# Second-layer rows split before they are turned, and turned by DMA transposes instead of TensorE

## The chip, the cores and the metric

One core of a Trainium2 chip runs the whole kernel. The metric is the device time of one launch in microseconds, the median of a few runs. Engines are TensorE (PE in the rows; PEld is its weight load), VectorE (DVE), ScalarE (ACT), GpSimd (POOL) and SyncE (SP), which issues most DMAs.

## The reference

Two pre-normalized graph layers on x (2048 nodes, 256 features) with a sparse 0/1 adjacency. The first is a mix of a graph attention and a graph convolution, with gates. The second, which the change touches, is an attention inside 32 groups of 64 nodes:

```python
h = relu(layernorm(x))
x = x + L0(h, adj, adj, ...)
h = relu(layernorm(x))
query, key, value = h @ Wq.T + bq, h @ Wk.T + bk, h @ Wv.T + bv
a = where(mask, query @ key.T * scale, 0.0)
scores = (a + adj + adj) * where(mask, 1.0, -1e6)
x = x + (softmax(scores) * mask) @ value
```

Nodes outside a row's group (mask 0) still count in the softmax's maximum and denominator; the kernel adds their share through row_b, outer_part and row_sums below.

## The kernel before

Nodes are on the partitions in 16 tiles of 128; the second layer goes through them in 8 pairs (NQ = 8, p = 0 to 7). Every float32 factor of a product is split into a high and a low float16 part, and a product is three matmuls (high x high, high x low, low x high). The high part is a ScalarE copy, the low part a subtraction on VectorE or GpSimd.

The first layer's attention runs in NC = 4 stages of 512 target nodes (k), each over 8 pairs of source tiles (q). For each step ScalarE makes exponentials (raw) and their high part (high), VectorE masks them (mask) and makes the low part (low), and TensorE multiplies (attend). After a stage, its four tiles become the new x (keep_a, mix, tanh_mix, add_only), VectorE takes mean and variance (new_moments), GpSimd raises the variance to the power -1/2 (inv_new_deviation) and VectorE makes the bias (shifts). Stages 0 to 2 are done early; rows 12 and 13, then 14 and 15, come out after the last stage (LAST = 3).

In the second layer, a pair p goes through these steps, each on one engine:

- normalize(p), ScalarE: two activations (line 810) write the normalized rows h1 in float32.
- turn_h1(p), TensorE: four 128x128 float32 transposes into a PSUM bank (line 1136). h1T_high(p), ScalarE (816), and h1T_low(p), VectorE (1863), take them out as float16 parts.
- keys(p), TensorE: twelve matmuls with the joint query-key weight (1013, into bank_l). keys_high (823, ScalarE) and keys_low (1870, VectorE) split the result.
- values(p, n), TensorE: six matmuls for each of two tiles (1013, into bank_b). keep_values (1882 and 1884, VectorE), values_high (829, ScalarE) and values_low (593, GpSimd) follow.
- scores(p), TensorE (1176, 1178, 1182); maxima(p), VectorE (1891); the row bias row_b, on VectorE (1898) for p = 0, 5, 6, 7 and on GpSimd (row_bias, 600) for p = 1 to 4.
- exponents(p, n), ScalarE (836), with a small exponential (841) for the outer part, which outer_part (605, GpSimd) prepares. row_sums(p), GpSimd (611, 614, 616), adds the denominators.
- turn_p(p), TensorE (1189), pT_high (846, ScalarE), pT_low (1903, VectorE), gather(p), TensorE (1225), results(p), VectorE (1928, 1933), store, SP (452).

Every engine works off its own instructions strictly in the order in which they are written, with waits on semaphores; there is no planner. That order is written by hand, and the change edits it. In the steady loop TensorE does, for p = 4 to 6: turn_h1(p + 1), keys(p), values(p, 0), turn_p(p - 3), values(p, 1), scores(p - 1), gather(p - 3). gather(p) waits for pT_low(p), for values_low(p) and for results(p - 1), which frees its bank.

The h1, h1T16, gT16 and prob buffers lie in the half of adjt that the stage k = 2 used, so nothing of them is written before that stage's masks and sums are done.

Of the kernel before, what the change touches and what calls it, by code (L numbers as in the profile page):

```python
# [2116 lines left out]
```

## Time and profile before

| what | us |
|---|---|
| median of 3 runs | 233.04 |
| lowest and highest run | 232.83 and 234.08 |
| the profiled execution, first to last instruction (span) | 231.0 |
| TensorE busy in the span | 222.2 |
| VectorE busy | 183.1 |
| ScalarE busy | 160.1 |
| GpSimd busy | 61.9 |

The profile covers one execution and gives its time as the span; the device time of a run holds the span and what lies before its first and after its last instruction. A matmul's row is longer than its share of a sequence, since matmuls overlap: two neighbouring starts tell what one costs.

### The profile page before, as it was taken

The page shows a single profiled execution, that of the slowest core. Times are in us where ns is not written, and L with a number is a line of the kernel's source. Part 1 is how long each engine was busy: PE and PEld are TensorE (multiplying, and loading weights), DVE is VectorE, ACT ScalarE, POOL GpSimd, SP SyncE. Part 2 cuts the span into 40 slices and gives each one's busy share as a digit, 9 for nine tenths or more (in the row PEclk, how much of TensorE's full clock was granted, in tenths as well). Part 3 has the DMA queues.
Part 4 walks back from the last instruction along what each step waited for, and adds up shares of the span by engine and source line. Part 5 has one row for each costly group of instructions (what it writes and reads, how often), then busy time and mean ns, then how long its engine had stood idle before and what let it go on. Part 6 is the DMA issues. An engine that isn't in the chain of part 4 may idle for free. (4 is left out here: it accounts for less than half of the span.)

```text
span 231.0 us, 5379 instructions
## 1 busy us (share of the span) xinstructions
PE 222.2 (96%) x2042; PEld 194.5 (84%) x2042; DVE 183.1 (79%) x452; ACT 160.1 (69%) x308; POOL 61.9 (27%) x115
## 2 busy tenths in 40 slices
PE   7899999999999999999999999999999999999971
PEld 6788888888888888888888888888888889999951
DVE  2589778899995967599984499987699949997783
ACT  3768835899966764995651794666995855888760
POOL 4525860000034000001910001730012043576540
PEclk9799999999999999999999999999999999999999
DMA  6999399007989100752400000000000000012123
GB/s 186 359 374 386 113 332 387 15 0 248 285 316 386 44 3 0 259 177 111 173 12 4 0 0 4 1 3 0 3 0 0 3 0 4 0 50 79 48 72 128
DMA packets 20092, 26.34 MB, mean 114 GB/s; under 512 B 1889, under 2 KB 11873, under 8 KB 20065
## 3 DMA queue, kind: packets, MB, share of 16 engines
q1 hardware_dynamic: 19376, 25.71, 32.2%
q8 instruction: 17, 0.28, 0.5%
q10 hardware_dynamic: 688, 0.27, 0.4%
q14 instruction: 11, 0.08, 0.1%
HBM read 23.88 MB, written 2.10 MB: 112 GB/s over the span
## 5 line engine op out<-in xcount | busy, mean ns | idle before, releaser
L1091 PE MATMUL bank_a<-hd,e_hi 128*128 128x257 f16 x256 | 70.3, 274 | 0.0
L1089 PE MATMUL bank_a<-hd,e_hi 128*128 128x257 f16 x256 | 69.7, 272 | 0.0
L1093 PE MATMUL bank_a<-hd,e_lo 128*128 128x257 f16 x256 | 69.4, 271 | 0.0
L1065 PE MATMUL bank_b<-hb,adjt 128*128 128x259 f16 (+1 forms) x512 | 66.5, 273 | 0.2 <-DVE xb L1661 0.2
L1065 PEld LDWEIGHTS bank_b<-hb,adjt 128*128 128x128 bf16 x512 | 49.3, 97 | 7.5 <-DVE xb L1661 0.5
L704 ACT ACTIVATE e_hi<-e_slot 128x1024 f16<-128x1024 f32 x32 | 33.6, 1051 | 26.7 <-PE bank_a L1093 15.6
L1669 DVE SCALAR_TENSOR_TENSOR e_slot<-e_slot,adjt 128x1024 f32<-128x1024 f32 x32 | 39.0, 1219 | 9.0 <-ACT e_slot L697 9.0
L1675 DVE SCALAR_TENSOR_TENSOR e_lo<-e_slot,e_hi 128x1024 f16<-128x1024 f32 x32 | 39.0, 1219 | 7.3 <-ACT e_hi L704 7.2
L697 ACT ACTIVATE e_slot<-s_row,nbias 128x512 f32<-128x512 f32 x64 | 42.3, 709 | 0.2
L570 POOL TENSOR_TENSOR rs_all<-veb,half_neg 128x2 f32<-128x2 f32 x8 | 6.6, 823 | 88.2 <-DVE veb L1848 88.2
L1089 PEld LDWEIGHTS bank_a<-hd,e_hi 128*128 128x128 f16 x256 | 24.7, 96 | 4.0
L1093 PEld LDWEIGHTS bank_a<-hd,e_lo 128*128 128x128 f16 x256 | 25.2, 98 | 3.3
L1091 PEld LDWEIGHTS bank_a<-hd,e_hi 128*128 128x128 f16 x256 | 24.6, 96 | 3.3
L786 ACT ACTIVATE xa<-bank_a,ga 128x256 f32<-128x256 f32 x16 | 6.4, 474 | 10.1 <-DVE ga L1820 10.1
L593 POOL TENSOR_TENSOR adjt<-adjt 128x512 f16<-128x512 f32 x8 | 9.3, 1158 | 14.0 <-ACT adjt L829 14.0
L1013 PE MATMUL bank_b<-w_v,adjt 128*128 128x257 f16 x96 | 12.7, 273 | 0.0
L1013 PE MATMUL bank_a<-wb,x_all 128*128 128x262 f16 x96 | 11.9, 274 | 0.0
L1013 PE MATMUL bank_l<-adjt,w_qk 128*128 128x256 f16 x96 | 11.8, 273 | 0.0
L1013 PE MATMUL bank_a<-wsa,x_all 128*128 128x256 f16 x96 | 11.6, 272 | 0.0
L1870 DVE SCALAR_TENSOR_TENSOR adjt<-bank_l,u_s,adjt 128x256 f16<-128x256 f32 x16 | 7.0, 479 | 5.8 <-ACT adjt L823 5.8
L565 POOL TENSOR_TENSOR ninv<-nsq,half_neg 128x4 f32<-128x4 f32 x1 | 1.9, 1939 | 35.0 <-DVE nsq L1735 35.0
L1013 PEld LDWEIGHTS bank_a<-wb,x_all 128*128 128x128 f16 x96 | 9.2, 98 | 1.5 <-DVE norm_sq L1596 0.2
(238 smaller groups left out, 380.8 us busy)
## 6 DMA issues: line engine op xcount, KB each, us to landing
adjt<-in_adj_t SPq DMA_DIRECT2D x16, 1024.0 KB, 9.1
x_all<-in_x SPq DMA_DIRECT2D x4, 512.0 KB, 5.3
out<-adjt SPq DMA_DIRECT2D x16, 128.0 KB, 1.9
adjt<-in_x SPq DMA_DIRECT2D x3, 512.0 KB, 7.4
diag<-in_adj SPq DMA_DIRECT2D x16, 64.0 KB, 3.6
adjt<-in_x SPq DMA_DIRECT2D x2, 256.0 KB, 3.7
e_slot<-in_L_gnn_W_gcnb ACTq DMA_DIRECT2D x1, 256.0 KB, 4.0
e_slot<-in_W_saT SPq DMA_DIRECT2D x1, 256.0 KB, 4.8
```

Of the source, the lines that this page charges most:

```text
L570: eng.tensor_tensor(rs_all[:, first:last], veb[:, r0:r1], half_neg[:, 0:r1 - r0], ALU.pow) \
L593: eng.tensor_tensor(v16[:, p % 4, :, 1, :], v32[:, p % 2, :, :], v16[:, p % 4, :, 0, :], ALU.subtract) \
L697: ins = eng.activation(slot_words(g)[:, n * CW:(n + 1) * CW], s_row[:, k * CW:(k + 1) * CW], ACT.Exp, scale=SLOPE - 1.0, bias=nbias[:, j:j ...
L704: eng.activation(high_words(g), slot_words(g), ACT.Copy, scale=E_SCALE).then_inc(hi_ready, 1)
L1013: mm = eng.matmul(bank, left(kk, a), right(kk, b), start=(kk == 0 and a + b == 0), stop=(kk == KT - 1 and a == 1))
L1065: eng.matmul(B[:, r % 2, 0:cols], adjt_block(k, j, r), hb16[:, j, part, 0:cols], start=(j == 0 and part == 0), stop=(j == NT - 1 and part ...
L1089: eng.matmul(A[:, r, 0:D + 1], high, hd16[:, j, 0, 0:D + 1], start=(j == 0), stop=False, skip_group_check=True)
L1091: eng.matmul(A[:, r, 0:D + 1], high, hd16[:, j, 1, 0:D + 1], start=False, stop=False, skip_group_check=True)
L1093: mm = eng.matmul(A[:, r, 0:D + 1], low, hd16[:, j, 0, 0:D + 1], start=False, stop=(j == NT - 1), skip_group_check=True)
L1669: eng.scalar_tensor_tensor(out=slot_words(g), in0=slot_words(g), scalar=1.0, in1=adjt_words(k, 2 * q, 0, PW), op0=ALU.min, op1=ALU.mult) \
L1675: eng.scalar_tensor_tensor(out=low_words(g), in0=slot_words(g), scalar=E_SCALE, in1=high_words(g), op0=ALU.mult, op1=ALU.subtract) \
L1870: eng.scalar_tensor_tensor(out=gT16[:, p % 3, c, 1, :], in0=KEYS[:, c * 2 * P:(c + 1) * 2 * P], scalar=u_s[:, c:c + 1], in1=gT16[:, p % 3, ...
```

## The change

The normalized rows are split in their own layout and only then turned. normalize writes each tile twice, as float32 into h1 and as float16 into the high half of h1n16, both with two buffers (ROWS = 2); h1_low(p), new on GpSimd, subtracts the two into the low half. Two DMA transposes for each pair, issued on SP, turn 128 rows of 512 float16 each into h1T16, which now has a place for all eight pairs. turn_h1 on TensorE, h1T_high on ScalarE and h1T_low on VectorE go. normalize(p) waits for h1_low and the transposes of pair p - 2, whose buffers it takes; keys and values wait for the transposes. Keys alternate between two PSUM banks, one of which turn_h1 had used. The factor H1_SCALE comes into the rows through the variance. row_bias leaves GpSimd: VectorE makes the row bias for every p. Pair 6 is normalized one tile at a time right after keys_high(3) and after exponents(1), pair 7 in the loop's first round; GpSimd's order is edited to fit.

```diff
 room = adjt[:, 0:CHUNK]
-h1 = room[:, 0:4096].rearrange("p (a t d) -> p a t d", a=8, t=2)
-h1T16 = room[:, 4096:6144].bitcast(F16).rearrange("p (a k s n) -> p a k s n", a=4, k=KT, s=2)
+h1 = room[:, 0:1024].rearrange("p (a t d) -> p a t d", a=2, t=2)
+h1n16 = room[:, 1024:2048].bitcast(F16).rearrange("p (a t s d) -> p a t s d", a=ROWS, t=2, s=2)
+h1n16_rows = room[:, 1024:2048].bitcast(F16).rearrange("p (a t c) -> p a t c", a=ROWS, t=2)
+h1T16 = room[:, 2048:6144].bitcast(F16).rearrange("p (a s k n) -> p a s k n", a=NQ, s=2, k=KT)
+h1T16_blocks = room[:, 2048:6144].bitcast(F16).rearrange("p (a c n) -> p a c n", a=NQ, c=2 * KT)
 gT16 = room[:, 6144:7680].bitcast(F16).rearrange("p (a k s n) -> p a k s n", a=3, k=KT, s=2)
...
-TURN, KEYS, VALUES = L[:, 0, :], L[:, 1, :], B[:, :, :]
+VALUES = B[:, :, :]
 b_norm = L[:, 0, 0:4]
+def keys_bank(p):
+    return L[:, p % 2, :]
+def turned(p):
+    return 16 * 2 * (p // ROWS + 1)
...
+    def turn_h1(p):
+        eng.wait_ge(h1_lo_made, p + 1)
+        for n in range(2):
+            eng.dma_start_transpose(h1T16_blocks[:, p, :, n * P:(n + 1) * P],
+                                    h1n16_rows[:, p % ROWS, n, :]).then_inc(h1_turned[p % ROWS], 16)
+    for p in range(NQ):
+        turn_h1(p)
     for i in range(NT):
...
+    def h1_low(p):
+        eng.wait_ge(h1_ready, 4 * p + 4)
+        eng.tensor_tensor(h1n16[:, p % ROWS, :, 1, :], h1[:, p % 2, :, :], h1n16[:, p % ROWS, :, 0, :],
+                          ALU.subtract).then_inc(h1_lo_made, 1)
...
-    def row_bias(p):
-        eng.wait_ge(mw_ready, p + 1)
-        eng.wait_ge(lift_ready, p + 1)
-        for c in range(2 * p, 2 * p + 2):
-            op = eng.tensor_scalar(row_b[:, c:c + 1], neg_mw[:, c:c + 1], s_post[:, 0:1], lift[:, c:c + 1], ALU.mult, ALU.min)
-        op.then_inc(row_b_ready, 1)
...
     outside(0)
     for k in range(1, NC):
+        if k == LAST:
+            h1_low(0)
+            h1_low(1)
+            h1_low(2)
         inv_new_deviation(CT * k - CT, CT * k - 2)
+        if k == LAST:
+            h1_low(3)
         inv_new_deviation(CT * k - 2, CT * k)
         if k < LAST:
             outside(k)
     eng.wait_ge(scale_1_made, SCALES)
+    h1_low(4)
+    h1_low(5)
     values_low(0)
     outside(LAST)
     values_low(1)
     inv_new_deviation(CT * LAST, CT * LAST + 2)
     outer_part(0)
-    row_bias(1)
     outer_part(1)
+    h1_low(NQ - 2)
     eng.wait_ge(x1_ready, NT)
     values_low(2)
+    inv_new_deviation(CT * LAST + 2, NT)
     row_sums(0)
     for p in range(4, NQ - 1):
-        row_bias(p - 2)
         outer_part(p - 2)
         values_low(p - 1)
         if p == 4:
-            inv_new_deviation(CT * LAST + 2, NT)
+            h1_low(NQ - 1)
         row_sums(p - 3)
     values_low(NQ - 2)
     outer_part(NQ - 3)
...
-    def normalize(p):
+    def normalize_tile(p, n):
+        i = 2 * p + n
         eng.wait_ge(nb_ready, 2 * p + 2)
...
             eng.wait_ge(b_summed, CT * LAST)
-        for n in range(2):
-            i = 2 * p + n
-            eng.activation(h1[:, p, n, :], x1_all[:, i * D:(i + 1) * D], ACT.Relu,
+        wait(eng, h1_lo_made, p - 1)
+        if p >= ROWS:
+            eng.wait_ge(h1_turned[p % ROWS], turned(p - ROWS))
+        for into in (h1[:, p % 2, n, :], h1n16[:, p % ROWS, n, 0, :]):
+            eng.activation(into, x1_all[:, i * D:(i + 1) * D], ACT.Relu,
                            scale=rs_all[:, i:i + 1], bias=nb_all[:, i:i + 1]).then_inc(h1_ready, 1)
-    def h1T_high(p):
-        eng.wait_ge(h1_turned, p + 1)
-        wait(eng, s_summed, p - 3)
-        eng.activation(h1T16[:, p % 4, :, 0, :], TURN.rearrange("p (k n) -> p k n", k=KT), ACT.Copy,
-                       scale=H1_SCALE).then_inc(h1T_hi_made, 1)
+    def normalize(p):
+        normalize_tile(p, 0)
+        normalize_tile(p, 1)
...
         for c in range(KT):
-            eng.activation(gT16[:, p % 3, c, 0, :], KEYS[:, c * 2 * P:(c + 1) * 2 * P], ACT.Identity,
+            eng.activation(gT16[:, p % 3, c, 0, :], keys_bank(p)[:, c * 2 * P:(c + 1) * 2 * P], ACT.Identity,
                            bias=u_s[:, c:c + 1]).then_inc(g_hi_made, 1)
...
                     normalize(2)
                 if q == 2:
                     normalize(3)
-                if q == 3:
-                    h1T_high(0)
                 if q == 4:
                     normalize(4)
                 if q == 5:
                     keys_high(0)
-                    h1T_high(1)
+                    normalize(5)
                 if q == 6:
-                    normalize(5)
                     values_high(0)
                     keys_high(1)
     keep_a(LAST, 0, 2)
-    h1T_high(2)
     tanh_mix(LAST, 0, 2)
     values_high(1)
     keys_high(2)
     keep_a(LAST, 2, CT)
-    h1T_high(3)
     tanh_mix(LAST, 2, CT)
-    h1T_high(4)
     exponents(0, 0)
     exponents(0, 1)
     keys_high(3)
+    normalize_tile(NQ - 2, 0)
     pT_high(0)
     values_high(2)
     exponents(1, 0)
     exponents(1, 1)
+    normalize_tile(NQ - 2, 1)
     for p in range(4, NQ - 1):
         values_high(p - 1)
-        h1T_high(p + 1)
         exponents(p - 2, 0)
         keys_high(p)
         pT_high(p - 3)
+        if p == 4:
+            normalize_tile(NQ - 1, 0)
         exponents(p - 2, 1)
-        if p in (4, 5):
-            normalize(p + 2)
+        if p == 4:
+            normalize_tile(NQ - 1, 1)
     values_high(NQ - 2)
     exponents(NQ - 3, 0)
     pT_high(NQ - 4)
...
-    def turn_h1(p):
-        eng.wait_ge(h1_ready, 2 * p + 2)
+    def keys(p):
         if p == 0:
             eng.wait_ge(z_kept, NC)
-        wait(eng, h1T_lo_made, p)
+            eng.wait_ge(w_1_lo_made, 4)
+        eng.wait_ge(h1_turned[p % ROWS], turned(p))
+        wait(eng, g_lo_made, KT * (p - 1))
         for c in range(KT):
-            for n in range(2):
-                mm = eng.transpose(TURN[:, (2 * c + n) * P:(2 * c + n + 1) * P],
-                                   h1[:, p, n, c * P:(c + 1) * P], ident[:, :])
-        mm.then_inc(h1_turned, 1)
-    def keys(p):
-        if p == 0:
-            eng.wait_ge(w_1_lo_made, 4)
-        eng.wait_ge(h1T_lo_made, p + 1)
-        wait(eng, g_lo_made, KT * p)
-        for c in range(KT):
-            mm = three_products(KEYS[:, c * 2 * P:(c + 1) * 2 * P],
+            mm = three_products(keys_bank(p)[:, c * 2 * P:(c + 1) * 2 * P],
                                 lambda kk, part: w_qk16[:, kk, part, c * P:(c + 1) * P],
-                                lambda kk, part: h1T16[:, p % 4, kk, part, :])
+                                lambda kk, part: h1T16[:, p, part, kk, :])
         mm.then_inc(g_summed, 1)
...
-        if n == 0:
-            eng.wait_ge(h1T_lo_made, NQ)
-        else:
-            eng.wait_ge(g_lo_made, KT * NQ)
+        eng.wait_ge(g_lo_made, KT * (NQ - 1 + n))
         eng.transpose(last_turned(n), prob[:, p % 2, n * P:(n + 1) * P], ident[:, :]).then_inc(p_turned, 1)
...
     values(1, 1)
-    turn_h1(2)
     for j in range(NT - 4, NT):
...
     values(2, 1)
-    turn_h1(3)
     scores(0)
...
     for p in range(3, NQ - 1):
-        turn_h1(p + 1)
         keys(p)
...
         eng.wait_ge(mvb_ready, last)
-        eng.tensor_scalar(veb[:, r0:r1], mvb[:, r0:r1, 1], LN_EPS, None, ALU.add).then_inc(ve_ready, n)
+        eng.tensor_scalar(veb[:, r0:r1], mvb[:, r0:r1, 1], LN_EPS, 1.0 / H1_SCALE ** 2, ALU.add, ALU.mult) \
+           .then_inc(ve_ready, n)
...
                           AX, ALU.max, negate=True).then_inc(mw_ready, 1)
-        if 1 <= p < ROWS_ON_POOL:
-            return
         eng.wait_ge(mw_ready, p + 1)
         eng.wait_ge(lift_ready, p + 1)
-        wait(eng, row_b_ready, p)
         eng.scalar_tensor_tensor(out=row_b[:, own], in0=neg_mw[:, own], scalar=s_post[:, 0:1],
...
     shifts(NT - 4, NT - 2)
-    h1T_low(3)
     maxima(0)
...
     maxima(1)
-    h1T_low(4)
     add_only(LAST, 2, CT)
...
         results(p - 4)
-        h1T_low(p + 1)
+        if p == 4:
+            shifts(NT - 2, NT)
         keys_low(p)
...
         keep_values(p)
-        if p == 4:
-            shifts(NT - 2, NT)
     maxima(NQ - 3)
```

## Rows read from the trace of the kernel before

**Rows 1.** The page, busy time of each engine, its share of the span, instructions.
```profile
PE 222.2 (96%) x2042; PEld 194.5 (84%) x2042; DVE 183.1 (79%) x452; ACT 160.1 (69%) x308; POOL 61.9 (27%) x115
```

**Rows 2.** Windows, steady loop of the second layer: busy by engine, granted clock, DMA.
```profile
core 0: us, PE busy (x) PEld busy (x) DVE busy (x) ACT busy (x) POOL busy (x), PEclk, DMA share, GB/s
200.00:210.00 10.00, 10.00 (x110) 9.12 (x109) 8.99 (x28) 8.95 (x28) 7.85 (x19) 1.00 0.15 48
```

**Rows 3.** Timeline of TensorE: start, us, engine, line, operation, output and inputs.
```profile
211.29 0.60 PE L1136 MATMUL bank_l<-ident,adjt 128*128 128x128 f32 x4
211.73 1.47 PE L1013 MATMUL bank_l<-adjt,w_qk 128*128 128x256 f16 x12
```

**Rows 4.** Groups by line, from 160 us on: busy, mean ns, idle before.
```profile
L593 POOL TENSOR_TENSOR adjt<-adjt 128x512 f16<-128x512 f32 x8 | 9.3, 1158 | 14.0 <-ACT adjt L829 14.0
...
L1863 DVE SCALAR_TENSOR_TENSOR adjt<-bank_l,adjt 128x512 f16<-128x512 f32 x8 | 5.5, 684 | 0.0
...
L816 ACT ACTIVATE adjt<-bank_l 128x512 f16<-128x512 f32 x8 | 4.8, 595 | 1.6 <-PE bank_l L1136 1.4
...
L600 POOL TENSOR_SCALAR st<-st,s_post,lift 128x1 f32<-128x1 f32 x8 | 3.4, 438 | 3.5 <-DVE st L1891 3.5
```

**Rows 5.** Timeline of TensorE: values(3, 0), gather(1) and gather(2).
```profile
198.36 0.83 PE L1013 MATMUL bank_b<-w_v,adjt 128*128 128x257 f16 x6
...
205.78 0.83 PE L1225 MATMUL bank_a<-adjt 128*128 128x256 f16 x6
...
210.64 0.82 PE L1225 MATMUL bank_a<-adjt 128*128 128x256 f16 x6
```

**Rows 6.** Timeline of ScalarE: normalize(3) and (5), then from exponents(0) to exponents(1).
```profile
171.64 1.08 ACT L810 ACTIVATE adjt<-x_all,nb_all,rs_all 128x256 f32<-128x256 f32 x2
...
182.69 1.08 ACT L810 ACTIVATE adjt<-x_all,nb_all,rs_all 128x256 f32<-128x256 f32 x2
...
197.74 0.45 ACT L836 ACTIVATE adjt<-bank_a,st,s_post 128x128 f32<-128x128 f32 x1
...
198.71 0.84 ACT L823 ACTIVATE adjt<-bank_l,u_s 128x256 f16<-128x256 f32 x2
199.44 0.38 ACT L846 ACTIVATE adjt<-bank_a 128x256 f16<-128x256 f32 x1
199.72 0.62 ACT L829 ACTIVATE adjt<-adjt 128x512 f16<-128x512 f32 x1
200.25 0.45 ACT L836 ACTIVATE adjt<-bank_a,st,s_post 128x128 f32<-128x128 f32 x1
```

**Rows 7.** Timeline of GpSimd: values_low(2), row_sums(0), row_bias(2), the late power.
```profile
200.49 1.16 POOL L593 TENSOR_TENSOR adjt<-adjt 128x512 f16<-128x512 f32 x1 [0.75 <-ACT adjt L829]
201.60 0.20 POOL L611 TENSOR_TENSOR st<-z_off,st 128x2 f32<-128x2 f32 x1
...
202.46 0.71 POOL L600 TENSOR_SCALAR st<-st,s_post,lift 128x1 f32<-128x1 f32 x2
...
204.52 0.72 POOL L570 TENSOR_TENSOR rs_all<-veb,half_neg 128x2 f32<-128x2 f32 x1
```

**Rows 8.** Timeline of VectorE: results(0), h1T_low(5), keys_low(4), pT_low(1).
```profile
202.91 0.15 DVE L1928 RECIPROCAL rz<-st 128x2 f32<-128x2 f32 x1
...
203.89 0.68 DVE L1863 SCALAR_TENSOR_TENSOR adjt<-bank_l,adjt 128x512 f16<-128x512 f32 x1
204.52 0.88 DVE L1870 SCALAR_TENSOR_TENSOR adjt<-bank_l,u_s,adjt 128x256 f16<-128x256 f32 x2
205.32 0.41 DVE L1903 SCALAR_TENSOR_TENSOR adjt<-bank_a,adjt 128x256 f16<-128x256 f32 x1
```

**Rows 9.** The page, DMA issues: KB each, median us from issue to landing.
```profile
out<-adjt SPq DMA_DIRECT2D x16, 128.0 KB, 1.9
diag<-in_adj SPq DMA_DIRECT2D x16, 64.0 KB, 3.6
```

**Rows 10.** Windows at the start of the kernel, columns as in Rows 2.
```profile
10.00:12.00 2.00, 2.00 (x6) 1.54 (x6) 1.76 (x8) 1.51 (x3) 0.58 (x1) 0.50 1.07 381
```

More of the change, by code:

```diff
@@ L49, in two_graph_layers @@
     TAIL = 3 + 2 * CLS
+    ROWS = 2
     QK_SCALE = float(D) ** -0.5
@@ L231, in two_graph_layers @@
         SCALES = 11
-        ROWS_ON_POOL = NQ - 3
         x_loaded = [sem(f"x_loaded{g}") for g in range(len(batches))]
@@ L339, in two_graph_layers @@
         h1_ready = sem("h1_ready")
-        h1_turned = sem("h1_turned")
-        h1T_hi_made = sem("h1T_hi_made")
-        h1T_lo_made = sem("h1T_lo_made")
+        h1_lo_made = sem("h1_lo_made")
+        h1_turned = [sem(f"h1_turned{n}") for n in range(ROWS)]
         v_summed = sem("v_summed")
@@ L970, in _ @@
                     eng.activation(h1T_all[:, :, bass.ds(i * P, P)],
-                                   L[:, 0, 0:D].rearrange("p (k n) -> p k n", k=KT), ACT.Copy) \
-                       .then_inc(all_h1T_kept, 1)
-                    eng.activation(h1T_one, L[:, 0, 0:D].rearrange("p (k n) -> p k n", k=KT), ACT.Copy) \
+                                   L[:, 0, 0:D].rearrange("p (k n) -> p k n", k=KT), ACT.Copy,
+                                   scale=1.0 / H1_SCALE).then_inc(all_h1T_kept, 1)
+                    eng.activation(h1T_one, L[:, 0, 0:D].rearrange("p (k n) -> p k n", k=KT), ACT.Copy,
+                                   scale=1.0 / H1_SCALE) \
                        .then_inc(all_h1T_kept, 1)
@@ L1155, in values @@
                         eng.wait_ge(w_1_lo_made, 4)
-                    eng.wait_ge(h1T_lo_made, p + 1)
+                    eng.wait_ge(h1_turned[p % ROWS], turned(p))
                     wait(eng, lift_ready, p)
                 mm = three_products(VALUES[:, n, 0:D + 1],
-                                    lambda kk, part: h1T16[:, p % 4, kk, part, n * P:(n + 1) * P],
+                                    lambda kk, part: h1T16[:, p, part, kk, n * P:(n + 1) * P],
                                     lambda kk, part: w_v16[:, kk, part, 0:D + 1])
@@ L1181, in scores @@
                         for a, b in ((0, 0), (0, 1), (1, 0)):
-                            mm = eng.matmul(into, gT16[:, p % 3, kk, a, at:at + P], h1T16[:, p % 4, kk, b, at:at + P],
+                            mm = eng.matmul(into, gT16[:, p % 3, kk, a, at:at + P],
+                                            h1T16[:, p, b, kk, at:at + P],
                                             start=False, stop=(kk == KT - 1 and a == 1), skip_group_check=True)
@@ L1241, in beside @@
                 if k == LAST:
-                    if q == 4 and place == 0:
-                        turn_h1(0)
                     if q == 5 and place == 2:
@@ L1353, in _ @@
                         attend(k, 1)
-            turn_h1(1)
             values(0, 0)
@@ L1859, in shifts @@
                    .then_inc(nb_ready, last - first)
-            def h1T_low(p):
-                eng.wait_ge(h1T_hi_made, p + 1)
-                eng.scalar_tensor_tensor(out=h1T16[:, p % 4, :, 1, :], in0=TURN.rearrange("p (k n) -> p k n", k=KT),
-                                         scalar=H1_SCALE, in1=h1T16[:, p % 4, :, 0, :],
-                                         op0=ALU.mult, op1=ALU.subtract).then_inc(h1T_lo_made, 1)
             def keys_low(p):
@@ L1869, in keys_low @@
                 for c in range(KT):
-                    eng.scalar_tensor_tensor(out=gT16[:, p % 3, c, 1, :], in0=KEYS[:, c * 2 * P:(c + 1) * 2 * P],
+                    eng.scalar_tensor_tensor(out=gT16[:, p % 3, c, 1, :], in0=keys_bank(p)[:, c * 2 * P:(c + 1) * 2 * P],
                                              scalar=u_s[:, c:c + 1], in1=gT16[:, p % 3, c, 0, :],
@@ L1944, in _ @@
                             mix(k - 1, r)
-                    if k == LAST and q == 3:
-                        h1T_low(0)
                     if g + RING < PAIRS:
@@ L1980, in _ @@
                             keys_low(0)
-                            h1T_low(1)
                         if q == 6:
@@ L1988, in _ @@
             mix(LAST, 1)
-            h1T_low(2)
             keep_values(1)
```

## The prediction

> **What bounds the kernel now.** I read the page first: TensorE is busy 96% of the span [rows 1]. Then the windows, for the stage that the change touches: TensorE is full there and ScalarE and VectorE nearly so, both at 9 us of 10 [rows 2]. So TensorE seems to set the time, with two engines close behind. The chain of waits is no help: it holds only the last 5 us. So I went to the timelines of the steady stretch, where each pair p goes keys, values, turn_p, scores, gather. There the reader is to see that gather(1) begins at 205.78, just as VectorE's pT_low(1) (205.32, 0.41 long) is done [rows 5, 8]: TensorE is full, but the other engines deliver with next to nothing in hand. Time taken from TensorE alone therefore pays only if ScalarE, GpSimd and VectorE come earlier by as much.
>
> **What TensorE loses.** One turn_h1 is four transposes; it begins at 211.29 and keys follow at 211.73 [rows 3], so it takes 0.44 us of the sequence. Eight of them: 8 x 0.44 = 3.5 us. This is the most that the change can give.
>
> **What the other engines lose and gain.** VectorE loses eight h1T_low of 0.684, 5.5 us, and takes over four small row terms. GpSimd loses eight row_bias instructions (3.4 us) and gains eight h1_low; their nearest row is values_low, the same operation on the same shape and types, 1.16 us busy [rows 4]. Back to back it takes 201.60 - 200.49 = 1.11 [rows 7]. ScalarE loses eight evictions of 0.595 [rows 4] and gains sixteen activations like those of normalize, two of which take 1.08, or 0.98 less the 0.1 by which neighbours overlap [rows 6]: 8 x 0.98 - 8 x 0.595 = 3 us more on an engine that is 9 tenths busy. For pairs 0 to 5 this lies beside slack: their results are asked for many microseconds later, and I cost it at nothing. If that cover were gone it would be a delay of 1 us for each normalize in ScalarE's queue. H1_SCALE moved into the variance costs nothing: the same instruction has a second operation. That keys now alternate two banks takes away a wait of TensorE that the dense rows do not show, and is worth nothing.
>
> **What is moved.** The order on the queues matters for pairs 6 and 7. ScalarE now normalizes pair 6 around exponents(1), with four activations ahead of values_high(3). On GpSimd h1_low(6) waits for the last of them, and behind it stand values_low(2), the late power for rows 14 and 15, and row_sums(0). VectorE's results(0) waits for row_sums(0), and behind it, in this order, stand shifts(14, 16), keys_low(4) and pT_low(1), for which TensorE's gather(1) waits. So one wait of GpSimd now reaches TensorE. I walk that path.
>
> First the start. Keys(3) ended at 198.36, where values(3, 0) begins [rows 5]; five turns (0 to 4) go before it, so now 198.36 - 5 x 0.44 = 196.16. With an estimate of 0.2 for the hand-over, ScalarE then runs keys_high(3) 0.73, the first tile of pair 6 0.98, pT_high(0) 0.28, values_high(2) 0.53, exponents(1) 0.97, the second tile 0.98. These come from the starts of neighbouring rows, 198.71, 199.44, 199.72, 200.25, and exponents(0) from 197.74 to 198.71 [rows 6]. Sum: 196.36 + 4.47 = 200.83.
>
> GpSimd: h1_low(6) 1.11, values_low(2) 1.11, the power 0.7 (row 0.72, less overlap), row_sums 202.46 - 201.60 = 0.86 [rows 7]. Sum 3.78, so 204.6.
>
> VectorE: results 203.89 - 202.91 = 0.98, shifts 0.1, keys_low 205.32 - 204.52 = 0.80, pT_low up to the gather 205.78 - 205.32 = 0.46 [rows 5, 8]. Sum 2.34; with 0.2 for the hand-overs gather(1) begins at 207.1. TensorE would be there at 205.78 - 6 x 0.44 = 203.1. **First wait: 4.0 us.**
>
> The same once more for pair 7. Its normalize needs shifts(14, 16), now done at 207.1 - 0.46 - 0.80 = 205.85. Then come a tile 0.98, exponents(2, 1) with its small exponential 0.5, a tile 0.98, then on GpSimd h1_low(7) 1.11 and row_sums(1) 0.86, then on VectorE 0.98 + 0.80 + 0.46. That is 6.7, with 0.2 for hand-overs gather(2) at 212.75. TensorE, from gather(1), needs 210.64 - 205.78 - 0.44 = 4.42 [rows 5] and is there at 211.5. **Second wait: 1.25 us.** For gather(3) nothing new stands in a queue, and I find no third wait. The end of the kernel keeps its order and moves as a whole.
>
> **The sum.** 4.0 + 1.25 - 3.5 = +1.75 us: the span goes from 231.0 to 232.75. The profiled execution's span is 2.0 us below the median of 233.04, which I put down to what lies outside the first and last instruction and leave as it is: 234.8.
>
> **The unknown: the DMA transposes.** The trace of before has none. Two go out for each pair, 128 KB each, on SP's queue, which is idle from the last refill to the first store. Nearest rows: a 128 KB store lands in 1.9 us, a 64 KB load of 512-byte rows in 3.6 [rows 9]. Below: 1.9 and half a microsecond for the second, about 2.5 a pair. Above, taking two of the 3.6 one after the other: 7.2. I take 4, nearer to the rows of like size. The tightest need is pair 3: its normalize, at 171.64 in before [rows 6] and about 1 us later now for the longer one ahead of it, ends near 174.6; h1_low(3) ends near 175.7; ScalarE wants its buffer back for normalize(5), one turn earlier than the 182.69 of before [rows 6], so at 182.2. That leaves 6.5 us for pair 3, and for pairs 2 and 3 one behind the other (h1_low(2) ends near 171.7, as normalize(2) runs just ahead of the step before) 10.5 us, or 5.25 each. At 4 it is hidden. At 7.2 and strictly serial pair 3 lands at 171.7 + 14.4 = 186.1, 4 us late on ScalarE. Pair 6 (subtracted at 201.9, keys after gather(2)) has 11 us, pair 7 (subtracted at 209.4, keys an iteration later) 8. The sixteen stores stand behind the last two transposes on SP, as turn_h1(7) goes out near 209.6; the first of them is then 5 us late, but the last leaves when it did, so that costs nothing. Where transposes took more than 8 us a pair, the last keys would wait as well.
>
> The Trainium skill (VectorE: DVE Perf Modes, "The three transpose paths") gives 1309 ns for a DMA transpose of 128x128, against 390 ns on TensorE, and advises TensorE where PSUM will do. No run here shows it; by it, an estimate, the eight blocks of a pair taken one after another need 10.5 us, which is beyond the third rival's point of decision, and eight pairs from 158 on need until 242, so that the time would be about 250.
>
> **Rivals.**
> *TensorE is the bound and the saving arrives* (0.16). For it: TensorE at 96% [rows 1], VectorE 5.5 us lighter, and ScalarE with waits of its own before exponents(0) that may let pair 6 start sooner than I walk. Against: the order on GpSimd. All of it gives 233.04 - 3.5 = 229.5. The point of decision is the start of gather(1): with the second wait kept, before 204.2 it is a gain over 0.5%, at 205.35 it is even.
> *Only the first wait shows* (0.24). If the second path is hidden, because ScalarE is ahead by then, the sum is 4.0 - 3.5 = +0.5, 233.5; if the first is also shorter by one values_low, 232.4.
> *The transposes come late* (0.08). It decides from 5.25 us a pair on, if one pair follows the other, from 6.5 if they overlap. Then ScalarE stands at normalize(5), with values_high(0), keys_high(1) and the last mix behind it, and the whole walk moves. At the upper bound of 7.2 that is 4 us, of which ScalarE's own waits there may take back 1: 234.8 + 3 to 4 = 238 to 239. For it: no row of before bounds a transpose. Against: the queue is idle and 128 KB is little [rows 9].
> *The clock falls in the first wait* (0.08). At the start, after a stretch in which TensorE had gaps, the granted clock was 0.50 in 10:12 [rows 10], the 1.2 GHz level. A wait of 4 us may do that too: 2 us at that level lose 1 us, of which the second wait hides some: 235.2 to 236.5. The Trainium skill (TensorE: Matmul & The Clock Gate, "Why this matters for your kernels") warns of idle gaps between bursts of matmuls; the trace of before shows no long one at full clock, so it leaves this open.
>
> **Numbers.** My forecast has 0.44, at 234.8, with its own range 234.2 to 236 (hand-overs and activation times off by 0.1 each over some twelve steps). About 0.5% (1.2 us) is what a measurement of this kernel can tell from no change. Faster by more: 0.16. Within: 0.24. Slower: 0.44 + 0.08 + 0.08 = 0.60. The range leaves out most of the full gain and most of the late transposes: 231.4 to 237.5.
>
> **What would show it.** Right: no transposes of h1 on TensorE, and 2 idle stretches there, ended by VectorE's pT_low, of about 4 us near 203 and 1.3 near 211.5; VectorE idle for some 3 us, waiting for GpSimd's row_sums(0); GpSimd waiting for ScalarE's normalize of pair 6 with values_low(2) behind it. Wrong: gather(1) before 205; TensorE or ScalarE waiting for a DMA; a transpose pair that takes over 5.25 us; a granted clock at 0.5 after the wait; GpSimd's subtraction far from 1.1 us.

## The result and the profile after

The changed kernel took 236.34 us, median of 4 runs (236.09 to 236.62); the kernel before took 232.94 beside it (232.51 to 234.08). The ratio is 1.0127, 95% interval 1.0084 to 1.0171 (the two medians alone give 1.0146): slower by 3.4 us where 1.8 were forecast. Its profiled execution spans 234.3 us. The ratios here and below leave out runs more than 1.5% above the fastest of their kernel: one each of experiments 1 (579.95 us), 2 (234.19) and 6 (233.54), and two of the kernel before.

The page of the changed kernel, busy time by engine [rows 1]:

```profile
PE 221.8 (95%) x2010; PEld 192.1 (82%) x2010; DVE 181.6 (77%) x448; ACT 163.0 (70%) x316; POOL 69.0 (29%) x115
```

TensorE has 32 matmul rows fewer, the transposes of h1, and hardly any less busy time. The windows say why. First the ten microseconds of [rows 2] again:

```profile
core 0: us, PE busy (x) PEld busy (x) DVE busy (x) ACT busy (x) POOL busy (x), PEclk, DMA share, GB/s
200.00:210.00 10.00, 6.31 (x54) 5.05 (x53) 5.71 (x18) 6.50 (x18) 6.01 (x10) 0.82 0.13 27
```

Where TensorE was full, ScalarE and VectorE busy for nine tenths of the time and GpSimd for eight, all five rows now stand for a third of the time or more, and the granted clock has a mean of 0.82. Cut more finely, for TensorE alone (busy time and instructions, granted clock, DMA):

```profile
core 0: us, PE busy (x), PEclk, DMA share, GB/s
200.00:206.00 6.00, 3.61 (x41) 1.00 0.22 45
206.00:207.00 1.00, 0.00 (x0) 0.74 0.00 0
207.00:213.00 6.00, 5.70 (x27) 0.50 0.25 41
213.00:214.00 1.00, 1.00 (x12) 0.85 1.08 27
214.00:216.00 2.00, 2.00 (x28) 1.00 0.85 263
```

TensorE stands until 207.3; the clock falls meanwhile, and TensorE then works at 0.50, its 1.2 GHz level, until 213.3. Its timeline at the two gathers of [rows 5], and the GpSimd timeline that answers to [rows 7] (L610 is h1_low, L615 values_low, L587 the late power, L626 to L631 row_sums):

```profile
207.30 1.46 PE L1235 MATMUL bank_a<-adjt 128*128 128x256 f16 x6 [3.69 <-DVE adjt L1899]
208.55 2.77 PE L1035 MATMUL bank_l<-adjt,w_qk 128*128 128x256 f16 x12
...
214.63 0.82 PE L1235 MATMUL bank_a<-adjt 128*128 128x256 f16 x6
```

```profile
201.06 1.16 POOL L610 TENSOR_TENSOR adjt<-adjt 128x512 f16<-128x512 f32 x1 [3.67 <-ACT adjt L836]
202.18 1.16 POOL L615 TENSOR_TENSOR adjt<-adjt 128x512 f16<-128x512 f32 x1
203.29 0.69 POOL L587 TENSOR_TENSOR rs_all<-veb,half_neg 128x2 f32<-128x2 f32 x1
203.96 0.19 POOL L626 TENSOR_TENSOR st<-z_off,st 128x2 f32<-128x2 f32 x1
...
204.54 0.31 POOL L631 TENSOR_SCALAR st<-st,v_inv 128x2 f32<-128x2 f32 x1
```

GpSimd idles 3.67 us for ScalarE's normalize of pair 6 (L836), and values_low(2), the power and row_sums(0) wait behind it. VectorE's side [rows 8] (L1924 and L1929 are results(0), L1862 the shifts, L1869 keys_low(4), L1899 pT_low(1)):

```profile
201.27 0.98 DVE L1852 TENSOR_SCALAR veb<-mvb 128x2 f32<-128x2 f32 x1
204.88 0.17 DVE L1924 RECIPROCAL rz<-st 128x2 f32<-128x2 f32 x1 [2.64 <-POOL st L631]
205.08 0.88 DVE L1929 SCALAR_TENSOR_TENSOR adjt<-bank_a,rz,x_all 128x256 f32<-128x256 f32 x2
205.87 0.25 DVE L1862 SCALAR_TENSOR_TENSOR nb_all<-mvb,rs_all 128x2 f32<-128x2 f32 x1
206.05 0.86 DVE L1869 SCALAR_TENSOR_TENSOR adjt<-bank_l,u_s,adjt 128x256 f16<-128x256 f32 x2
206.83 0.41 DVE L1899 SCALAR_TENSOR_TENSOR adjt<-bank_a,adjt 128x256 f16<-128x256 f32 x1
```

VectorE stands 2.64 us for row_sums(0) and then does the queue that the prediction named, in its order; the last of it releases gather(1). From gather(1) to gather(2) 7.33 us pass, against 4.86 in [rows 5].

The transposes, on the page's list of DMA issues (no size is given there, only the median from issue to landing), and the group of the new subtraction:

```profile
adjt<-adjt SPq DMA_TRANSPOSE x16, 2.5
```

```profile
L610 POOL TENSOR_TENSOR adjt<-adjt 128x512 f16<-128x512 f32 x8 | 9.3, 1163 | 28.4 <-ACT adjt L836 28.4
```

The first transpose of pair 6 keeps SP 1.19 us before the second goes out (its row is below), so a pair takes some 1.2 + 2.5 = 3.7 us; no row of the list of waits has an engine waiting for one.

```profile
202.24 1.19 SPq L508 DMA_TRANSPOSE adjt<-adjt  x1
```

### The profile page after: what moved, and what is told of

Read it like the earlier page. It is cut to its first block, busy times and chain, and to the rows that moved or that the text cites. A ratio compares the mean times of both kernels' runs of the same rounds, so it can differ in the third digit from the quotient of the medians.

```text
span 234.3 us, 5335 instructions
## 1 busy us (share of the span) xinstructions
PE 221.8 (95%) x2010; PEld 192.1 (82%) x2010; DVE 181.6 (77%) x448; ACT 163.0 (70%) x316; POOL 69.0 (29%) x115
## 4 chain that ended last, share of the span: by engine, by line
PE 57%; DVE 23%; issue 8%; ACT 6%; DMA 2%; POOL 1%; SPq 1%; DVEq 0%; ACTq 0%; POOLq 0%
PE bank_b L1087 18%; PE bank_a L1035 9%; PE bank_a L1111 6%; PE bank_a L1113 6%; PE bank_a L1115 6%; DVE e_lo L1679 5%; DVE e_slot L1673 4%; ACT adjt L836 2%; DVE xa L1831 2%; PE bank_l L1035 2%; DMA e_slot<-in_W_saT 2%; PE bank_l L1027 2%; DVE st6b L1847 2%; ACT e_slot L720 2%; PE bank_a L1235 2%
## 5 line engine op out<-in xcount | busy, mean ns | idle before, releaser
L727 ACT ACTIVATE e_hi<-e_slot 128x1024 f16<-128x1024 f32 x32 | 33.6, 1051 | 25.7 <-PE bank_a L1115 15.3
L587 POOL TENSOR_TENSOR rs_all<-veb,half_neg 128x2 f32<-128x2 f32 x8 | 7.4, 925 | 67.6 <-DVE veb L1852 67.6
L836 ACT ACTIVATE adjt<-x_all,nb_all,rs_all 128x256 f32<-128x256 f32 (+1 forms) x32 | 16.8, 590 | 3.4 <-DVE nb_all L1862 3.4
L610 POOL TENSOR_TENSOR adjt<-adjt 128x512 f16<-128x512 f32 x8 | 9.3, 1163 | 28.4 <-ACT adjt L836 28.4
L1035 PE MATMUL bank_b<-w_v,adjt 128*128 128x257 f16 x96 | 13.7, 285 | 0.1
L1035 PE MATMUL bank_l<-adjt,w_qk 128*128 128x256 f16 x96 | 13.1, 291 | 0.0
L1035 PEld LDWEIGHTS bank_b<-w_v,adjt 128*128 128x128 f16 x96 | 9.8, 102 | 2.0 <-issue 0.4
```

Source lines behind the costliest of these rows:

```text
L587: eng.tensor_tensor(rs_all[:, first:last], veb[:, r0:r1], half_neg[:, 0:r1 - r0], ALU.pow) \
L610: eng.tensor_tensor(h1n16[:, p % ROWS, :, 1, :], h1[:, p % 2, :, :], h1n16[:, p % ROWS, :, 0, :], ALU.subtract).then_inc(h1_lo_made, 1)
L727: eng.activation(high_words(g), slot_words(g), ACT.Copy, scale=E_SCALE).then_inc(hi_ready, 1)
L836: eng.activation(into, x1_all[:, i * D:(i + 1) * D], ACT.Relu, scale=rs_all[:, i:i + 1], bias=nb_all[:, i:i + 1]).then_inc(h1_ready, 1)
L1035: mm = eng.matmul(bank, left(kk, a), right(kk, b), start=(kk == 0 and a + b == 0), stop=(kk == KT - 1 and a == 1))
```

## The experiments

**The measure.** Executions of one kernel differ by some 3 us before the second layer begins: near 10 us TensorE works at 0.50 for a while, in most of them, and for how long differs. In 10:12 the kernel before had 0.50 [rows 10]; a second profile of the changed kernel (experiment 7) had 1.00:

```profile
10.00:12.00 2.00, 2.00 (x14) 1.60 (x13) 1.87 (x9) 1.25 (x3) 0.27 (x1) 1.00 1.06 381
```

So beside the timed ratio I use one stretch of each profile, from the start of keys(3) on TensorE to the end of the span. It is 231.0 - 197.05 = 33.95 us before and 234.3 - 194.72 = 39.58 after. The five turns ahead of it are outside. What they are worth is read from the first product of the first layer to keys(3), here before and then after:

```profile
14.21 1.51 PE L1013 MATMUL bank_a<-wb,x_all 128*128 128x262 f16 x12
...
197.05 1.47 PE L1013 MATMUL bank_l<-adjt,w_qk 128*128 128x256 f16 x12
```

```profile
13.88 1.51 PE L1035 MATMUL bank_a<-wb,x_all 128*128 128x262 f16 x12
...
194.72 1.47 PE L1035 MATMUL bank_l<-adjt,w_qk 128*128 128x256 f16 x12
```

That is 182.84 us before and 180.84 after (180.8 to 181.0 in every kernel without turn_h1): 2.0 us saved, where 5 x 0.44 = 2.2 were forecast. The column "against before" takes the 2.0 off, but not for experiment 5, which keeps its turns. The waits are TensorE's, ahead of the gathers; the next column is how long the clock stood at 0.50 in the stretch of slow clock around gather(1), part of which can lie in the wait itself. What stands behind the last matmul also differs between profiles, by some tenths of a microsecond.

| kernel | time ratio (95%) | wait 1 | wait 2 | at 0.50 | stretch | against before |
|---|---|---|---|---|---|---|
| before | 1 | 0 | 0 | 0 | 33.95 | 0 |
| changed | 1.0127 (1.0084 to 1.0171) | 3.69 | 0 | 6.8 | 39.58 | +3.6 |
| 1 subtraction later | 0.9995 (0.9949 to 1.0042) | 1.95 | 0 | 3.4 | 36.65 | +0.7 |
| 2 and power later | 0.9851 (0.9810 to 0.9892) | 1.01 | 1.22 | 0 | 35.37 | -0.6 |
| 3 and pair 7 later | 0.9892 (0.9827 to 0.9956) | 0.86 | 0.51 | 0 | 34.54 | -1.4 |
| 4 changed, filled | 1.0087 (1.0048 to 1.0126) | 0.42 | 1.23 | 0 | 38.15 | +2.2 |
| 5 row terms alone | 1.0037 (0.9990 to 1.0085) | 0.67 | 0 | 0 | 34.95 | +1.0 |
| 6 power first | 0.9938 (0.9892 to 0.9983) | 0.36 | 1.31 | 0 | 34.87 | -1.1 |
| 7 changed again | 1.0102 (1.0030 to 1.0174) | 3.69 | 1.22 | 0 | 38.07 | +2.1 |
| 8 pair 7 last | 0.9894 (0.9844 to 0.9945) | 0.36 | 0.15 | 0 | 34.02 | -1.9 |
| 9 changed, third time | 1.0123 (1.0051 to 1.0194) | 3.69 | 0 | 3.4 | 38.47 | +2.5 |
| 10 filled again | (one run, 233.69 us) | 0.42 | 1.23 | 0 | 38.11 | +2.2 |
| 11 longer wait | 1.0238 (1.0173 to 1.0303) | 7.37 | 0 | 10.2 | 43.29 | +7.3 |

**Experiments 1 and 2: the order on GpSimd.** From the changed kernel, experiment 1 puts h1_low(6) behind row_sums(0), and experiment 2 the power as well.

```diff
     outer_part(1)
-    h1_low(NQ - 2)
     eng.wait_ge(x1_ready, NT)
     values_low(2)
-    inv_new_deviation(CT * LAST + 2, NT)
     row_sums(0)
+    h1_low(NQ - 2)
+    inv_new_deviation(CT * LAST + 2, NT)
```

(In experiment 1 the power stays where it was.)

> The changed kernel with h1_low(6) moved on GpSimd from ahead of values_low(2) to behind row_sums(0); the late power stays ahead of row_sums(0). Theory (GpSimd's order makes the long wait of TensorE, and the clock falls because that wait is long): row_sums(0) no longer waits for pair 6's normalize, gather(1) begins near 205.5 instead of 207.3, TensorE waits about 2 us there instead of 3.7, the granted clock stays at 1.00, and a second wait of about 1.2 us shows before gather(2): 3.5 us saved, 3.6 us waited, so about 233.0, 3.3 below the changed kernel. Rival (the transposes or the row terms on VectorE cost the time): no change from 236.3.

> As the run before, with the power for rows 14 and 15 behind row_sums(0) and h1_low(6) too. Theory: the first wait shrinks to about 1 us (gather(1) near 204.3), the second stays at 1.2, so about 231.7, faster than before. Rival (the transposes cost it): 236.3 still.

The steps from keys(4) to gather(1) fell from 7.61 us (207.30 - 199.69) to 5.87 and 4.93; before they were 3.83. So the subtraction's place is worth 1.74 us, its own 1.11 and part of the wait for ScalarE ahead of it (some of that idle time passes to the power, which now waits 1.31 us for VectorE), and the power's 0.94. GpSimd in experiment 1, where the power waits for VectorE's moments, and in experiment 2:

```profile
198.90 1.16 POOL L615 TENSOR_TENSOR adjt<-adjt 128x512 f16<-128x512 f32 x1 [1.78 <-ACT adjt L853]
201.38 0.70 POOL L587 TENSOR_TENSOR rs_all<-veb,half_neg 128x2 f32<-128x2 f32 x1 [1.31 <-DVE veb L1852]
202.04 0.20 POOL L626 TENSOR_TENSOR st<-z_off,st 128x2 f32<-128x2 f32 x1
```

```profile
198.28 1.16 POOL L615 TENSOR_TENSOR adjt<-adjt 128x512 f16<-128x512 f32 x1 [1.78 <-ACT adjt L853]
199.40 0.20 POOL L626 TENSOR_TENSOR st<-z_off,st 128x2 f32<-128x2 f32 x1
```

Behind values_low(2) row_sums(0) now follows at once. Experiment 2 is faster than before, so the loss came from the place of these two instructions, not from the transposes. In experiment 1 the time was even, as expected, but the clock was not at 1.00: it fell to 0.50 after a wait of only 1.95 us, and the second wait did not show.

**Experiment 3** also takes pair 7 out of the way: normalized in one go behind exponents(2, 1), h1_low(7) behind row_sums(1), the late shifts behind pT_low(1).

```diff
     row_sums(0)
     h1_low(NQ - 2)
     inv_new_deviation(CT * LAST + 2, NT)
...
-        if p == 4:
-            h1_low(NQ - 1)
         row_sums(p - 3)
+        if p == 4:
+            h1_low(NQ - 1)
...
-            normalize_tile(NQ - 1, 0)
         exponents(p - 2, 1)
         if p == 4:
-            normalize_tile(NQ - 1, 1)
+            normalize(NQ - 1)
...
-        if p == 4:
-            shifts(NT - 2, NT)
         keys_low(p)
         pT_low(p - 3)
+        if p == 4:
+            shifts(NT - 2, NT)
```

> As the run before, with pair 7 moved too: its two tiles are normalized behind exponents(2, 1) instead of around it, h1_low(7) stands behind row_sums(1), and shifts(14, 16) behind pT_low(1). Theory: the second wait goes as well and most of the 3.5 us arrives: about 230.3. If TensorE is held elsewhere (the transposes of pair 7 late for keys(7)): 232 or more, with a wait before keys(7).

The second wait fell from 1.22 to 0.51 us: it does come from pair 7's work, but it did not go altogether, and the stretch shows a gain of 1.4 us where most of the 3.5 was expected. The first wait did not go below 0.86. What holds it there is a small VectorE instruction (the variance plus epsilon, two elements a partition), which stands for 0.99 us beside GpSimd's subtraction:

```profile
203.36 0.99 DVE L1850 TENSOR_SCALAR veb<-mvb 128x2 f32<-128x2 f32 x1
```

**Experiments 4 and 10: is it TensorE's idle time?** Thirty unread matmuls fill part of the first wait; the rest of the changed kernel is as it is.

```diff
         scores(p - 1)
+        if p == 4:
+            for n in range(30):
+                eng.matmul(L[:, 1, 0:2 * P], w_qk16[:, 0, 0, 0:P], h1T16[:, 4, 0, 0, :], start=True, stop=True)
         gather(p - 3)
```

> The changed kernel with 30 matmuls of 256 columns that nothing reads, put on TensorE between scores(3) and gather(1), 3.2 us of the 3.7 us in which it waits. Theory (the clock falls because TensorE is idle there): the granted clock stays at 1.00, gather(1) begins at 207.3 as before, gather(2) near 212.8 after a wait of about 1.2 us instead of 214.6, so about 234.7, 1.6 below the changed kernel although work was added. Rival (the clock falls for another reason, or it costs nothing on the path): 236.3 or more.

> The filled kernel of experiment 4 once more (30 unread matmuls between scores(3) and gather(1)). If TensorE's idle time is what lets the clock fall, the granted clock stays 1.00 through 200 to 216 us and the stretch from keys(3) to the end is 38.1 us again; if the fall has nothing to do with the idle time, it may fall here too, and the stretch is then above 39 us.

TensorE in experiment 4:

```profile
198.53 1.47 PE L1035 MATMUL bank_l<-adjt,w_qk 128*128 128x256 f16 x12
...
202.28 3.44 PE L1388 MATMUL bank_l<-adjt,w_qk 128*128 128x256 f16 x30
206.14 0.83 PE L1235 MATMUL bank_a<-adjt 128*128 128x256 f16 x6 [0.42 <-DVE adjt L1902]
...
211.95 0.83 PE L1235 MATMUL bank_a<-adjt 128*128 128x256 f16 x6 [1.23 <-DVE adjt L1902]
```

Gather(1) starts 7.61 us after keys(4), exactly as without the fill: what sets it is on the other engines. The clock stayed at 1.00 there in both profiles, and the second wait came out at its forecast size. But an unfilled kernel can look the same (next), and the timed ratio, 1.0087, lies inside the changed kernel's intervals. That filling keeps the clock up is thus consistent with these runs and not shown.

**Experiments 7 and 9: the changed kernel again**, unchanged.

> The changed kernel as it is, profiled and timed again beside the others. Theory: the same long wait before gather(1) and the same fall of the clock, from keys(3) to the end 39.6 us within 0.3. If the fall of the clock were a matter of the single execution: 37.9 to 38.2 in this one, with the clock at 1.00 after gather(1).

> The changed kernel once more, as it is. Both theories expect the same two causes of waits (3.7 us ahead of gather(1), on GpSimd's chain). They differ on the clock: if a wait of 3.7 us brings the clock down each time, the granted clock is 0.50 after gather(1) and the stretch from keys(3) to the end is near 39.6 us, as in its first profile; if it does so only in some executions, the stretch is 38.1 us with a clock of 1.00 and 1.2 us ahead of gather(2), as in its second profile, or 39.6.

TensorE in experiment 7, from keys(3) on:

```profile
194.03 1.47 PE L1035 MATMUL bank_l<-adjt,w_qk 128*128 128x256 f16 x12
...
206.61 0.83 PE L1235 MATMUL bank_a<-adjt 128*128 128x256 f16 x6 [3.69 <-DVE adjt L1899]
...
212.41 0.83 PE L1235 MATMUL bank_a<-adjt 128*128 128x256 f16 x6 [1.22 <-DVE adjt L1899]
```

Here the clock did not fall at all, after the same wait of 3.69 us. Both forecast waits stand in one profile, and with what was saved ahead of keys(3) it comes to 2.1 us above before. In experiment 9 the clock fell for 3.4 us (columns as above):

```profile
205.00:209.00 4.00, 0.62 (x12) 1.00 0.33 68
209.00:212.40 3.40, 3.09 (x15) 0.51 0.00 0
212.40:215.00 2.60, 2.60 (x31) 0.99 0.45 93
```

That ate up the second wait (gather(2) did not wait) and cost next to nothing more: up to the last gather the stretch is 229.06 - 196.73 = 32.33 us against 226.23 - 194.03 = 32.20 in experiment 7. (In the last gather the clock fell once more.) The 6.8 us of the first profile cost 39.58 - 38.07 = 1.5. Of five profiles with a first wait of 1.95 us or more four have the fall around gather(1), of the eight others, the two filled ones among them, none.

**Experiment 11: a longer wait.** The subtraction of values_low(2) is done four times over, so that row_sums(0) comes later.

```diff
     eng.wait_ge(v_hi_made, p + 1)
+    if p == 2:
+        for n in range(3):
+            eng.tensor_tensor(v16[:, p % 4, :, 1, :], v32[:, p % 2, :, :], v16[:, p % 4, :, 0, :], ALU.subtract) \
+               .then_inc(off_made, 1)
+            eng.wait_ge(off_made, 4 * NC + n + 1)
     eng.tensor_tensor(v16[:, p % 4, :, 1, :], v32[:, p % 2, :, :], v16[:, p % 4, :, 0, :], ALU.subtract) \
        .then_inc(v_lo_made, 1)
```

> The changed kernel with values_low(2)'s subtraction done four times over on GpSimd, each behind the end of the one before (3 x 1.16 = 3.5 us more ahead of row_sums(0)). Theory (GpSimd's order sets gather(1)): gather(1) starts 3.5 us later and its wait is 7.2 us instead of 3.69; the profile's stretch from keys(3) to the end is 41.6 us if the clock stays at 1.00 (with 1.2 us ahead of gather(2)), and about 43 to 44 if it falls. Rival (gather(1) waits for VectorE's or ScalarE's own work, GpSimd only the last to be seen): gather(1) moves by under 1 us. If the clock falls for the length of TensorE's wait, it falls here in this execution, where it did in one of two with 3.7 us.

GpSimd and TensorE in that kernel:

```profile
203.97 3.62 POOL L617 TENSOR_TENSOR adjt<-adjt 128x512 f16<-128x512 f32 x3
```

```profile
212.78 1.46 PE L1240 MATMUL bank_a<-adjt 128*128 128x256 f16 x6 [7.37 <-DVE adjt L1904]
```

3.69 us more on GpSimd (from 203.97 to 207.66, the start of the fourth) are 3.68 more of TensorE's wait: one for one. The clock was at 0.50 for 10.2 us, the longest of all, but over 4 us of that fell in the wait; TensorE worked at 0.50 for some 6 us, as in the first profile. The stretch, 43.29, lies in the 43 to 44 expected with a fall; against experiment 7 the fall cost 43.29 - 38.07 - 3.68 = 1.5 us, again as in the first profile.

**Experiment 5: the row terms alone.** From the kernel before, row_bias leaves GpSimd and VectorE makes every row term.

```diff
-    if 1 <= p < ROWS_ON_POOL:
-        return
     eng.wait_ge(mw_ready, p + 1)
     eng.wait_ge(lift_ready, p + 1)
-    wait(eng, row_b_ready, p)
...
-    row_bias(1)
     outer_part(1)
...
-        row_bias(p - 2)
         outer_part(p - 2)
```

> The kernel before with one part of the change alone: VectorE makes the row bias for every pair and row_bias leaves GpSimd. Theory (GpSimd's order around pair 6 costs the time): within 0.5% of before, and from the start of keys(3) to the end of the span within 0.4 us of the 33.95 of before. Rival (the row terms on VectorE cost it, as VectorE stands before gather): that stretch a microsecond or more longer.

In time it can't be told from before, but the stretch is 1.0 us longer where the theory allowed 0.4: on that measure the rival's condition was met. 0.75 us of it is there by gather(1), which waits 0.67, the only wait that is new; the rest stands behind the last matmul:

```profile
204.28 0.70 DVE L1846 TENSOR_SCALAR veb<-mvb 128x2 f32<-128x2 f32 x1
```

```profile
207.73 0.83 PE L1223 MATMUL bank_a<-adjt 128*128 128x256 f16 x6 [0.67 <-DVE adjt L1898]
```

VectorE's results(0) begins 204.90 - 198.25 = 6.65 us after keys(3), against 202.91 - 197.05 = 5.86 before, 0.79 later. The row term ahead of it makes 0.26 of that; the larger part, 0.54, is the variance instruction (L1846), which runs beside GpSimd's values_low(3), moved up by the missing row_bias, and takes 0.70 us instead of 0.17. So hardly anything is in hand at gather(1), as [rows 5, 8] had it.

**Experiments 6 and 8: a better order.** Experiment 6 puts the power ahead of h1_low(6), both behind row_sums(0). Experiment 8 then moves pair 7 a round later on ScalarE and on GpSimd.

```diff
     row_sums(0)
-    h1_low(NQ - 2)
     inv_new_deviation(CT * LAST + 2, NT)
+    h1_low(NQ - 2)
...
-        if p == 4:
+        if p == 5:
             h1_low(NQ - 1)
...
         pT_high(p - 3)
+        if p == 5:
+            normalize(NQ - 1)
         exponents(p - 2, 1)
-        if p == 4:
-            normalize(NQ - 1)
```

(Experiment 6 is the first move alone, from experiment 3; experiment 8 has all of it.)

> The kernel with pair 7 moved later, with one more exchange on GpSimd: the late power ahead of h1_low(6), both behind row_sums(0). In the run before, VectorE's two-element addition ahead of that power took 0.99 us beside h1_low(6), against 0.17 elsewhere. Theory (GpSimd's subtraction holds it up): it takes 0.2 us again, gather(1) and gather(2) begin 0.8 us earlier against keys(3), and from keys(3) to the end it is about 33.7 us instead of 34.5; with the 2.2 us saved ahead of keys(3) about 2.5 below before, 230.4. Rival (gather(1) is held by something else): no change from 34.5.

> The kernel of experiment 6 with ScalarE's normalizing of the last pair put behind its keep of the third turned softmax (in front of exponents(3,1)) and GpSimd's subtraction for it behind row_sums(2). Theory (the second wait goes from gather to gather: in experiment 6 the 2.08 us of normalizing stand between nb_all and the keys' low part that gather(2) waits for): the 1.31 us ahead of gather(2) fall to 0 to 0.2, keys(7) does not wait, and the stretch from keys(3) to the end goes from 34.87 to 33.6 us; fastest executions near 228.8 us. Rival (the late pair is then late for its transposes): gather(2) is on time but keys(7) waits 1 us or more for its transposes, and the stretch stays at 34.5 us or above.

In experiment 6 the first wait goes to 0.36 us, 0.5 less where 0.8 was expected, but the second goes back to 1.31, and the stretch comes to 34.87 instead of 33.7: the hold-up has moved from one small VectorE instruction to another, the bias (L1860), and behind it ScalarE normalizes pair 7 for 2.08 us ahead of the keys' high part, for which gather(2)'s queue waits:

```profile
205.43 0.94 DVE L1860 SCALAR_TENSOR_TENSOR nb_all<-mvb,rs_all 128x2 f32<-128x2 f32 x1
```

```profile
206.41 2.08 ACT L836 ACTIVATE adjt<-x_all,nb_all,rs_all 128x256 f32<-128x256 f32 x4 [0.92 <-DVE nb_all L1860]
```

In experiment 8 hardly any wait is left on TensorE:

```profile
203.93 0.83 PE L1233 MATMUL bank_a<-adjt 128*128 128x256 f16 x6 [0.36 <-DVE adjt L1897]
...
208.66 0.83 PE L1233 MATMUL bank_a<-adjt 128*128 128x256 f16 x6 [0.15 <-DVE adjt L1897]
...
213.45 0.83 PE L1233 MATMUL bank_a<-adjt 128*128 128x256 f16 x6 [0.21 <-DVE adjt L1897]
```

It took 230.70 us, median of 6 (230.29 to 232.48), beside 234.23 before, ratio 0.9894 (0.9844 to 0.9945). Its stretch was forecast at 33.6 and measured at 34.02, its fastest execution at 228.8 and measured at 230.29; 0.7 of the stretch is those three waits, and keys(7) does not wait. By the ratios it and experiments 2, 3 and 6 all beat both kernels, experiment 6 by the least (its median is 233.01, beside 233.27). Which of the four is best the times don't tell, as their intervals overlap; by the stretch it is experiment 8.

## Why the prediction was right, and where its sizes were off

**TensorE's 3.5 us.** Right. The turns are gone, and experiment 8, with 1.9 us of gain, 0.7 of waits left and 0.5 ahead of gather(0) (next), accounts for 3.1 of it once nothing else stands in the way.

**The first wait.** Right in place, in chain and nearly in size: 3.69 us for 4.0, gather(1) at 207.30 for 207.1. Experiments 1, 2 and 11 show that the place of h1_low(6) and of the power on GpSimd makes it. That the wait is shorter although gather(1) is later comes from TensorE, which was itself late: from keys(3) to gather(0) it is 4.30 us now, 3.80 before. Two small gaps stand there, and the second ends with pT_low(0), which had waited 0.37 us for ScalarE. The walk had pair 6's first tile ahead of pT_high(0) on ScalarE, but took TensorE to be on time at gather(0). ScalarE was done with pair 6 at 200.98 (199.88 + 1.10), for 200.83. So gather(1) began 0.2 us after its forecast and TensorE came to it 0.5 after, which leaves the wait 0.3 short.

**The second wait.** Right: 1.22 us for 1.25 in experiment 7, and experiment 3 shows pair 7 as its cause. In the first profile the slow clock hid it.

**The sum.** At full clock, experiment 7: 3.69 + 1.22 + 0.5 - 3 x 0.44 = 4.1 us inside the stretch, measured 38.07 - 33.95 = 4.12; less the 2.0 ahead of it +2.1, forecast +1.75. The forecast mechanism is the one that ran. That 4.1 and 4.12 agree so closely is partly luck: the five turns ahead of keys(3) brought 0.40 us each, not 0.44, and from the start of the last matmuls to the end it is 232.1 - 227.23 = 4.87 us in experiment 7, against 231.0 - 225.87 = 5.13 before, which no term of the sum has.

**The clock.** This is the term that was mis-sized. The measured 236.34 lies outside the main forecast's own range of 234.2 to 236 and inside that of the rival in which the clock falls, 235.2 to 236.5, to which I gave a chance of 0.08; a clock of 0.50 after the wait was also on my list of signs of being wrong. I priced 2 us at that level and a net cost of 0.4 to 1.7. The fall came in two of three profiles of the changed kernel, for 6.8 and 3.4 us, at a net cost of 1.5 and 0.1 (the latter without the slow last gather of that profile). The three stretches, +3.6, +2.1 and +2.5, have a mean of 2.7; the three timed differences are 236.34 - 232.94 = 3.4, 235.39 - 233.27 = 2.1 and 236.77 - 234.23 = 2.5. The Trainium skill (TensorE: Matmul & The Clock Gate, "Why this matters for your kernels") warns of idle gaps between bursts of matmuls; these traces agree in the main, with 0.50 after four of the five longest, and its rule should have had more of the chance. What decides in which execution it falls stays open.

**The transposes.** Estimated at 4 us a pair, measured 1.2 + 2.5 = 3.7, nowhere waited for. The Trainium skill's 1309 ns for a block of 128x128 (VectorE: DVE Perf Modes, "The three transpose paths") would have made 10.5 us a pair, an estimate from that page's figure. Here four such blocks go out in one instruction and land in a median of 2.5 us, about 0.6 a block: the measurement decides, and the late-transpose rival is out.

**Row terms on VectorE.** I had them as small. In experiment 5 one of them makes 0.26 us on the way to gather(1), and the variance instruction beside GpSimd's subtraction, which I had not costed at all, 0.54. Inside the whole change VectorE idles 2.64 us at that place for row_sums(0), so neither is seen there.

## What to carry to other kernels

Where one engine looks full, check at the consumer how long ago its last input was ready; if it was ready only just then, work taken from the full engine alone buys idle time. When an instruction that waits for another engine is put into an in-order queue, list everything behind it up to the next thing that the bound engine needs: here the place of two instructions on GpSimd made the difference between +2.1 and -0.6 us, both at full clock. An idle stretch on TensorE can cost more than its length (1.5 us more in two profiles here, next to nothing in two others), so a change that trades busy time for gaps is priced with the slower clock too.

## What had not been expected of the hardware

VectorE's instruction on two elements a partition took 0.17 us in experiment 6, where no subtraction ran beside it, and 0.98 us beside one in the changed kernel: it starts at 201.27 and ends at 202.25, GpSimd's ends at 201.06 + 1.16 = 202.22. In experiment 8 the bias does the same, 203.79 + 0.95 = 204.74 against 203.56 + 1.16 = 204.72, VectorE's row first:

```profile
203.79 0.95 DVE L1860 SCALAR_TENSOR_TENSOR nb_all<-mvb,rs_all 128x2 f32<-128x2 f32 x1
```

```profile
203.56 1.16 POOL L615 TENSOR_TENSOR adjt<-adjt 128x512 f16<-128x512 f32 x1
```

The Trainium skill (SBUF — State Buffer, "SBUF: two separate sides") has VectorE and GpSimd share one port pair, which a GpSimd instruction, or a VectorE instruction of the kinds that the page names, holds for its whole length once it has started; the matching ends agree with that. So moving a GpSimd subtraction also moves which VectorE instruction pays for it.

The slow clock at the start of the kernel is not fixed either: 3.4 us at 0.50 before and in the first profile of the changed kernel, 6.8 in experiments 3 and 5, none in experiments 2, 4 and 7. In experiments 6, 9 and 11 the windows also read 1.00 there, but the rows on TensorE are nearly as long as at 0.50. The same eight matmuls take 3.63 us in experiment 3, wholly at 0.50; in experiments 7 and 9 they are:

```profile
9.15 1.90 PE L1129 MATMUL bank_b<-wk_b,wqk_in 128*128 128x257 f32 x8
```

```profile
11.19 3.53 PE L1129 MATMUL bank_b<-wk_b,wqk_in 128*128 128x257 f32 x8
```

So a granted clock of 1.00 is to be checked against the length of the matmuls' rows. The first product of the first layer begins at 12.57 us in experiment 4 and at 15.92 in experiment 3; that alone spreads the runs by more than most of the edits here are worth.
